# Ones times ones on TensorE ahead of the first data, and all node sums ahead of the first chunk, in a two-layer graph kernel

### What is the reference?

```python
h = jnp.maximum(_layernorm(x, axis=-1), 0.0)
x = x + _L0_gnn_ref(h, adj, L0_gnn_W, L0_gnn_a)
h = jnp.maximum(_layernorm(x, axis=-1), 0.0)
x = x + _L1_gnn_ref(adj, h, adj, L1_gnn_W, L1_gnn_b)

# _L0_gnn_ref(x, adj, W, a)
h = x @ W.T
s_i, s_j = h @ a1, h @ a2
e = leaky_relu(s_i[:, None] + s_j[None, :], negative_slope=0.2)
att = softmax(where(adj > 0, e, NEG_INF), axis=1)
return att @ h

# _L1_gnn_ref(adjacency, inputs, attention_projection, W, b)
x = attention_projection * adj @ inputs
return relu(x @ W + b)
```

### What does the change do?

Before its first product TensorE waits for `ones` and issues 14 float32 products of ones by ones (28 instructions) into a bank that is overwritten later. `SUMS` is changed: 8 node blocks instead of 2 stand ahead of the product that spreads the largest score, the next 14 (instead of 11) between it and the first chunk, and none (instead of 9) behind the chunks of group 0.

```diff
 NT = 3
 KACT = 3
-SUMS = (2, 13, 15, 17, 19, 20, 21, 22, 22)
+WARM = 14
+SUMS = (8, 22, 22, 22, 22, 22, 22, 22, 22)
 BESIDE = (0, 0, 3, 3, 1, 1, 1, 1)
...
+            pe.wait_ge(consts, 2)
+            for _ in range(WARM):
+                mm(aux[1][:, 0:P], ones[:, :], ones[:, :], start=True, stop=True, skip_group_check=True)
             pe.wait_ge(a_spread, 2)
             pe.wait_ge(w0_here, 16)
```

### What did one profiled run look like?

One profiled execution on the slowest core, in us unless ns is written; L12 is line 12 of the kernel. 1 busy time (PEld: TensorE's weight loads), 2 busy tenths in 40 slices (PEclk: granted clock), 3 DMA queues, 4 the chain that ended last, 5 costly groups with the idle time before them and its releaser, 6 DMA issues.

```text
span 390.8 us, 8519 instructions
## 1 busy us (share of the span) xinstructions
PE 378.0 (97%) x3299; PEld 300.3 (77%) x3299; DVE 228.8 (59%) x744; ACT 199.5 (51%) x434; POOL 73.2 (19%) x137
## 2 busy tenths in 40 slices
PE   3998999999999999999999999999999999999996
PEld 2987899989989988988988988986545554554596
DVE  5989999888768768768768768764210310110112
ACT  4999987576596586686686686642200000000010
POOL 3951220151240140101221130010432000000000
PEclk9999999999999999999999999999999999999999
DMA  7699999729999399105688674000199991000000
GB/s 242 59 106 140 108 108 108 81 72 146 107 107 107 30 88 107 20 0 52 56 80 73 62 70 37 0 0 0 14 107 106 124 125 40 27 27 2 27 29 29
DMA packets 15327, 27.57 MB, mean 71 GB/s; under 512 B 1992, under 2 KB 2888, under 8 KB 15176
## 3 DMA queue, kind: packets, MB, share of 16 engines
q0 software_dynamic: 11520, 20.98, 55.3%
q1 hardware_dynamic: 3496, 6.24, 4.8%
q10 hardware_dynamic: 288, 0.07, 0.1%
HBM read 88.08 MB, written 2.11 MB: 231 GB/s over the span
## 4 chain that ended last, share of the span: by engine, by line
PE 91%; DVE 7%; DMA 1%; ACT 1%; issue 0%; SPq 0%; DVEq 0%
PE aux L969 28%; PE acc L884 28%; PE aux L887 19%; PE acc L892 5%; PE acc L890 4%; DVE XAB L584 2%; PE acc L952 2%; PE aux L925 2%; DMA x<-x_dram 1%; DVE M L515 1%; PE aux L919 1%; DVE neg L625 1%; DVE st L499 1%; PE acc L825 1%; DVE pos L618 1%
## 5 line engine op out<-in xcount | busy, mean ns | idle before, releaser
L884 PE MATMUL acc<-XAB,pos 128*128 128x258 f16 x1008 | 225.1, 273 | 2.2 <-DVE neg L625 2.2
L887 PE MATMUL aux<-XAB,neg 128*128 128x258 f16 x672 | 151.0, 272 | 0.0
L382 ACT ACTIVATE key<-s_row,bsj 128x512 fp8e4<-128x512 f32 x192 | 123.6, 710 | 32.9 <-DVE neg L625 32.8
L884 PEld LDWEIGHTS acc<-XAB,pos 128*128 128x128 fp8e4 x1008 | 98.4, 98 | 11.9 <-DVE neg L625 2.7
L969 PE MATMUL aux<-M,h 128*128 128x512 fp8e4 x384 | 84.2, 379 | 0.0
L892 PE MATMUL acc<-XAB,neg 128*128 128x129 f16 x336 | 74.9, 223 | 0.0
L890 PE MATMUL acc<-XAB,neg 128*128 128x129 f16 x336 | 73.7, 219 | 0.0
L887 PEld LDWEIGHTS aux<-XAB,neg 128*128 128x128 fp8e4 x672 | 65.4, 97 | 8.0
L969 PEld LDWEIGHTS aux<-M,h 128*128 128x128 f16 x384 | 37.5, 98 | 43.5
L618 DVE TENSOR_TENSOR pos<-M,key 128x512 uint32<-128x512 uint32 x64 | 44.2, 691 | 38.3 <-PE acc L892 27.9
L791 DVE TENSOR_TENSOR tt<-acc,b 128x128 f32<-128x128 f32 x32 | 7.3, 284 | 90.6 <-PE acc L952 90.6
(11 more groups left out here) (103 smaller groups left out, 307.2 us busy)
## 6 DMA issues: line engine op xcount, KB each, us to landing
M<-adj_dram POOLq DMA_DIRECT2D x64, 256.0 KB, 12.0
XAB<-adj_dram POOLq DMA_DIRECT2D x16, 256.0 KB, 18.9
x<-x_dram SPq DMA_DIRECT2D x8, 256.0 KB, 4.5
out_dram<-x SPq DMA_DIRECT2D x7, 256.0 KB, 2.3
s_row<-s_dram SPq DMA_DIRECT2D x1, 1280.0 KB, 7.1
s_row<-s_dram SPq DMA_DIRECT2D x1, 512.0 KB, 8.7
out_dram<-x SPq DMA_DIRECT2D x1, 128.0 KB, 1.7
out_dram<-x SPq DMA_DIRECT2D x2, 64.0 KB, 1.8
```

The costliest lines, as they stand in the source:

```text
L382: last = a(key[:, o + k * IG:o + (k + 1) * IG].bitcast(F8), s_row[:, g * IG:(g + 1) * IG], ACT.Relu, bias=bsj[:, j:j + 1], scale=BIG, satu ...
L884: mm(acc[b][:, 0:2 * W], dp, XA[:, j, :, :].rearrange("p k w -> p (k w)"), start=first, stop=end, skip_group_check=True)
L887: last = mm(aux[b][:, 0:2 * W], dn, XB[:, j, :, :].rearrange("p k w -> p (k w)"), start=first, stop=end, skip_group_check=True)
```

### What were the times without the change?

| | |
|---|---|
| time, median of 3 runs | 392.75 us (392.48 to 392.75) |
| time of the profiled execution | 392.65 us |
| its span | 390.8 us |
| mean granted clock | 0.999 |
| PE busy | 378.0 us, 97% |
| DVE busy | 228.8 us, 59% |
| ACT busy | 199.5 us, 51% |
| POOL busy | 73.2 us, 19% |
| first TensorE work | at 6.78 us |
| PE busy by stretch, 4 to 8, 8 to 12, 12 to 16, 16 to 20 us | 1.22, 3.97, 3.77, 3.83 us |
| PE busy by stretch, 28 to 32, 32 to 36, 36 to 40 us | 2.66, 3.62, 3.56 us |
| PE busy, 40 to 48 and 48 to 56 us | 8.00 and 8.00 us |

### What was predicted before the run?

VectorE was taken to set the pace up to about 40 us, TensorE never resting from the fourth chunk on. Gains of 0.57 + 0.35 + 0.1 = 1.0 us, less some 0.1 of friction, gave 391.85 us, range 391.2 to 393.7.

### What happened to the run time?

The kernel needs nearly the same time, 0.34% more.

The kernel after takes 394.12 us (median of 8 runs) against 392.69 us before (8 runs): ratio 1.0034, 95% interval 1.0025 to 1.0043, slower by 1.43 us. The profiled execution has a span of 392.2 us, 390.8 before. The forecast was 391.85 us.

A forecast was written before the change was run, and what follows sets the result against it.

The forecast's parts named there:

- If they bring the fast pace and it lasts: Opening, TensorE: the added matmuls would bring a lasting fast pace, shortening early transposes and score products; eight sums take 2.2 us.
- The 17 us: Opening, TensorE at the fast pace: when the last score columns would end, letting eight sums fit ahead of the spread.
- The ones products cost nothing by themselves: Start of kernel: 28 added matmuls at 201 ns each end by about 6.6 us, before the first real one at 6.78.
- VectorE's wait of 0.57 us for the first score columns goes: VectorE's path in the opening: faster transposes and score products remove this wait, a gain of 0.57 us.
- 0.35 us from a shorter spread of the largest score: VectorE's path in the opening: the fast pace saves about half of the 0.80 us of the maximum's spread.
- Nine sums out of the chunks bring only about 0.1 us: Later chunks: VectorE keeps pace there, so taking nine sums out frees only about 0.1 us.
- The masks ready at 55.6 us: Later chunks: masks ready then and matmuls starting at 55.69 us were given as evidence that VectorE keeps pace.
- The fourteen sums between the spread and the first chunk are harmless: Between spread and first chunk: the other 14 sums take 3.8 us and end about where that chunk begins.
- The other side: Opening: light work at 10 to 18 us restores half pace, eight sums delay the spread; 393.8 us; slower given 0.23.

### Why was the prediction wrong?

**The main cause.** The change puts six more node sums on TensorE ahead of the product that spreads the largest score, which VectorE, and through it everything up to the first chunk and beyond, waits for. TensorE ran at 1.2 GHz there (granted clock 0.50 from 14 to 22 us), the eight sums took 3.76 us, and the spread of the largest score began 2.84 us after its operand was begun (19.18 to 22.02 us), against 0.38 us before (20.00 to 20.38 us). The sum closes: 0.82 us won ahead of it, 2.84 - 0.38 = 2.46 us lost at it, 0.17 us won from the start of the product to VectorE's read of it (0.67 for 0.84 us), so the read comes 22.69 - 21.22 = 1.47 us later; the kernel is 1.43 us slower, 394.12 against 392.69 us. With only these six put behind the spread and all else as changed, the kernel took 391.77 us, 2.35 us less. With the moved sums and no ones product it took 394.30 us. The clock is the other half of the cause: with 13 more products of ones in TensorE's waits, which held it at 2.4 GHz up to 17 us, the eight sums stood in the same place and the kernel took 392.06 us. The products ahead of them ran fast there, so the sums began at 16.71 instead of 18.46 us, and against the same kernel with two sums ahead they held up the read by only 0.24 us. From the read to the product that closes the first group of rows it is 38.09 to 38.13 us in every kernel profiled, so what the change does behind the read is worth nothing.

**The step that failed: "If they bring the fast pace and it lasts".** The forecast took the likeliest case to be that the 28 halves of ones products bring the fast pace and that it lasts, that the last score products end about 17 us, and that eight sums then take 2.2 us and fit ahead of the spread. The pace came and did not last. It was there by 6.8 us (four halves in 0.61 us, where the 28 ones took 213 ns each), fell at about 13.3 us, when TensorE had been without work since 12.6 us, and returned after 23 us. The last score products began at 16.74 us and took 1.87 us, the sums started at 18.46 us, at 0.45 us each instead of 0.27 us. The speed-up itself opened the gap: TensorE finished its score products earlier and waited 2.10 us for ScalarE's copy `s_turned`, where before the change it had waited 0.23 us. The 17 us were right for a pace that lasts: with more products of ones in TensorE's waits the last score products ended at 16.85 us. But a wait for another engine stood in the way, and the forecast did not look for it. The profile of before had a warning. There TensorE was busy 3.77 us of the 4 us from 12 to 16 us and 3.83 of the next 4, and the 22 halves of node sums (one sum is two halves in the profile) from 21 us on still took 201 ns each: much of that busy time was products of two columns or four rows, and it did not bring the pace. Work that could not raise the pace was a weak reason to think that it would hold it. That the gap is what lost the clock is argued more than shown: filled with products of ones, the same stretch kept it, but with only two sums ahead of the spread it fell at about 12.7 us, just as the gap began, and with the ones products alone just before 10 us, after 3 us in which TensorE was busy for 1.71.

The Trainium skill, in "TensorE: Matmul & The Clock Gate", Part 1, calls the throttled state the default, which activity releases. The trace agrees for the rise (14 products of ones by ones, 28 halves, in 5.97 us, 213 ns each, then four halves in 0.61 us, 153 ns each) and, in the kernel after, for the fall in the gap.

**The ones products cost nothing by themselves: right.** They ended about 6.8 us, some 0.3 us after the first real operands were there, and nothing waited for that: with them and the sums in their old places the kernel took 391.88 us against 392.52 us of the kernel before beside it (ratio 0.9981), 0.64 us less. That is about the 0.57 us of the score columns' wait, but the one profile of that kernel is of an execution of 392.95 us, in which the clock fell at 10 us and nothing was won, so that this wait is what the other runs saved is not shown.

**VectorE's wait of 0.57 us for the first score columns goes: right.** The score products took 1.02 us instead of 1.77, and VectorE went on at 11.23 us without a wait. With the earlier landing of x (0.16 us) it made the operand of the spread begin 0.82 us sooner.

**0.35 us from a shorter spread of the largest score: not reached.** The product ran with the clock low. Its read came 0.67 us after its start instead of 0.84 us, and it started 1.64 us later.

**Nine sums out of the chunks bring only about 0.1 us: right that it is little, and the 0.1 us did not come.** From VectorE's read of the spread to the product that closes the first group (group 0) it is 38.10 us before and 38.09 us after. VectorE needs 3.96 us from one mask to the next in the later chunks of that group, about as long as TensorE needs with the sums. Without them TensorE waits 0.17 us ahead of each of these chunks. (The masks ready at 55.6 us, which the prediction took for the seventh chunk's, are those of the eighth and last.)

**The fourteen sums between the spread and the first chunk are harmless: right.** Even twenty there, which pushed the first chunk to 25.95 us, left no loss, since TensorE's waits in the next chunks took it up.

**The other side was named and priced, and given too small a chance.** The prediction's way to a slower kernel was that TensorE falls back to the slow pace and eight sums then push the spread late: 393.8 us, with a chance of 0.23, and outside its own range, which ended at 393.7. The delay is this one. The occasion was another: it laid the fall to light work, and in the changed kernel the clock fell while TensorE had no work at all, between 12.6 and 14.74 us. It put 0.40 us on a sum at half pace, from the 201 ns of those 22 halves; the last of them already ran fast (single records of 421 ns up to 24.8 us, of 275 ns from there), so that mean was too low. Measured are (22.23 - 18.60) / 8 = 0.45 us, by the chain of waits, where the sixteen halves take 3.62 us. Eight times 0.05 us is 0.4 us, about the 0.3 us from 393.8 to 394.12 us.

### What carries over to other kernels?

Optional work that stands ahead of an urgent product on the same engine can delay it: put it behind that product, or into a stretch in which the engine surely waits, and price it at the slow clock. A clock raised by warm-up work makes the engine wait more, and these waits may lose it again, so follow the granted clock, and the durations of one shape, up to the last place where the forecast needs the fast one. Before moving work out of a loop for gain, see which engine sets its pace there; when they run level, the move turns into waits.

### What did the runs show of the hardware that was not expected?

The granted clock of the profile reads 1.00 in the opening of the kernel before, while halves of node sums take 201 ns each from 21 us on and 125 ns at 43 us. In the kernel after, the 28 halves of products of ones by ones take 213 ns each under a reading of 1.00. The column shows 1.00 until the trace has its first entry on the clock, at about 24.8 us in the kernel before and 6.5 us in the kernel after, so in an opening durations of one shape decide. The Trainium skill, "TensorE: Matmul & The Clock Gate", in the caveats on the trace's clock events in Part 1, advises against full trust in single events; here durations contradicted the reading ahead of the first one, and agreed with it from then on.

Before the change TensorE was busy 3.97 of the 4 us from 8 us on, then 3.77, 3.83 and 3.62 us of each 4 us, and it was slow up to about 24.8 us. With more products of ones in its waits it was busy 1.85 us from 14 to 16 us and 2.00 us from 16 to 18 us, and the clock fell at about 17.1 us, behind products of four rows and of two columns. So a busy TensorE did not mean a fast one. The fall also moves between kernels with the same instructions up to there: at about 13.3 us in the kernel after, and just before 10 us with the ones products alone. What decides it was not tried.
